# Second expert layer: gates of two hidden tiles in one step, second products after every gate pair, a ring of eight

### What is the reference?

```python
NE, TOPK = (8, 2)
HID = int(8 / 3 * C)                      # 170
flat = _rmsnorm(x, ln2_w).reshape(-1, Cx)
probs = jax.nn.softmax(flat @ router_w.T, axis=-1)
tp, ti = jax.lax.top_k(probs, TOPK)
tp = tp / (jnp.sum(tp, axis=-1, keepdims=True) + 1e-09)
weights = jnp.sum(tp[..., None] * jax.nn.one_hot(ti, NE, dtype=flat.dtype), axis=1)
out = jnp.zeros_like(flat)
for e in range(NE):
    hh = jax.nn.silu(flat @ w1[e].T) * (flat @ w3[e].T)
    out = out + weights[:, e:e + 1] * (hh @ w2[e].T)
return x + out.reshape(Bx, Tx, Cx)
```

### What was edited?

In the silu layer the gate parts of a token stand twice in `G_all`, once in each half of the rows (copied in `gates`), and `spread` likewise. At every odd step PE issues the gate products of that step and of the one before, one on each half of its rows; at even steps it issues none. The first products wait for `up` of two steps earlier, not for `gated`. `sums` are issued from one list, in order, after every gate pair, once the tiles are two steps old; `gated` has eight buffers in place of four. The keeping, turning and adding of a chunk move to later steps. The gelu layer keeps its form.

```diff
@@ -2035,9 +2035,14 @@
                 do(f"val{k}", tt(hit[:, k], hit[:, k], along(best[:, k]), ALU.mult))
             do("both", tt(eq[:], hit[:, 0], hit[:, 1], ALU.add))
             do("gate", tt(gate[:], eq[:], along(rnorm[:]), ALU.mult))
-            split(nc.vector, step, at["gate"], g_s[:, :, 0:E], g_s[:, :, 32:32 + E],
-                  g_s[:, :, 64:64 + E], gate[:], g_rest[:])
-            nc.vector.tensor_copy(g_s[:, :, 96:96 + E], g_s[:, :, 0:E]).then_inc(step, 1)
+            G = 32 if layer else 16
+            split(nc.vector, step, at["gate"], g_s[:, :, 0:E], g_s[:, :, G:G + E],
+                  g_s[:, :, 2 * G:2 * G + E], gate[:], g_rest[:])
+            if layer:
+                nc.vector.tensor_copy(g_s[:, :, 96:96 + E], g_s[:, :, 0:E]).then_inc(step, 1)
+            else:
+                dve.wait_ge(step, at["g_lo"])
+                nc.vector.tensor_copy(g_s[:, :, C:C + 2 * G + E], g_s[:, :, 0:2 * G + E]).then_inc(step, 1)
             for b in range(0, B, 2):
                 need(dve, gates_turned, b + 1)
                 nc.vector.tensor_copy(G_all[:, b * S:(b + 1) * S], p_g[0][:]).then_inc(gates_kept[0], 1)
@@ -2098,6 +2103,7 @@
 def experts(nc, tag, kind, hid, ident, w, X_all, G_all):
 
 
+
     gelu = kind == "gelu"
     hidden = w["w2"].shape[0]
     NK = (hidden + P - 1) // P
@@ -2105,7 +2111,9 @@
     CH = 512
     NCH = B * S // CH
     J = CH // P
-    RG = 4
+    RG = 4 if gelu else 8
+    keep_at = lambda n: 1 if gelu or n % 2 == 0 else 2
+    turn_at = lambda n: keep_at(n) + (1 if gelu else 2)
     RA = 4 if gelu else 2
     uses = [len(range(r, NK, RG)) for r in range(RG)]
     pairs = [list(range(k, min(k + 2, NK))) for k in range(0, NK, 2)]
@@ -2137,7 +2145,8 @@
                                "loaded", "zeroed", "b_split"))
         used = [m.sem(f"used{r}") for r in range(RG)]
         block = m.block()
-        loads = [(spread_raw[k * 32:k * 32 + E, 0:hidden], w["spread"]) for k in range(3)]
+        at_rows = [32 * k for k in range(3)] if gelu else [C * r + 16 * k for r in range(2) for k in range(3)]
+        loads = [(spread_raw[k:k + E, 0:hidden], w["spread"]) for k in at_rows]
         loads.append((w2[:, 0:full, :], w["w2"][0:full * P, :].rearrange("(k p) c -> p k c", p=P)))
         if gelu:
             loads += [(w_in[half(r)].rearrange("c (k n) -> c k n", n=P),
@@ -2178,7 +2187,7 @@
                                              X_all[half(r), n * CH:(n + 1) * CH], start=True, stop=True).then_inc(a_made, 1)
                 else:
                     need(pe, act_done, q - 1)
-                    need(pe, gated_done, q - 1)
+                    need(pe, up_done, q - 1)
                     for r, p in enumerate((p_a, p_b)):
                         nc.tensor.matmul(p[q % 2][:], w_in[half(r), k * P:(k + 1) * P],
                                          X_all[half(r), n * CH:(n + 1) * CH], start=True, stop=True).then_inc(a_made, 1)
@@ -2186,9 +2195,16 @@
             def spread_gate(n, k):
 
                 q = n * NK + k
-                need(pe, gated_done, q - 1)
-                nc.tensor.matmul(p_g[q % 2][:], spread[:, k * P:(k + 1) * P], G_all[:, n * CH:(n + 1) * CH],
-                                 start=True, stop=True).then_inc(g_made, 1)
+                if gelu:
+                    need(pe, gated_done, q - 1)
+                    nc.tensor.matmul(p_g[q % 2][:], spread[:, k * P:(k + 1) * P], G_all[:, n * CH:(n + 1) * CH],
+                                     start=True, stop=True).then_inc(g_made, 1)
+                elif q % 2 == 1:
+                    need(pe, gated_done, q - 1)
+                    for r in range(2):
+                        n, k = divmod(q - 1 + r, NK)
+                        nc.tensor.matmul(p_g[r][:], spread[half(r), k * P:(k + 1) * P],
+                                         G_all[half(r), n * CH:(n + 1) * CH], start=True, stop=True).then_inc(g_made, 1)
 
             def sums(n, pair):
 
@@ -2213,6 +2229,16 @@
 
             def chunk(n):
 
+                if not gelu:
+                    for k in range(NK):
+                        first(n, k)
+                        spread_gate(n, k)
+                        q = n * NK + k
+                        while q % 2 == 1 and due and due[0][0] * NK + due[0][1][-1] <= q - 2:
+                            sums(*due.pop(0))
+                        if k == turn_at(n) and n > 0:
+                            turn(n - 1)
+                    return
                 rest = list(left) if n > 0 else []
                 if rest and NK % 2:
 
@@ -2227,10 +2253,11 @@
                     if k >= 3 and k % 2:
                         sums(n, pairs[(k - 3) // 2])
 
+            due = [(n, pair) for n in range(NCH) for pair in pairs] if not gelu else []
             for n in range(NCH):
                 chunk(n)
-            for pair in left:
-                sums(NCH - 1, pair)
+            for n, pair in due or [(NCH - 1, pair) for pair in left]:
+                sums(n, pair)
             turn(NCH - 1)
 
         @block.scalar
@@ -2254,7 +2281,7 @@
                                              bias=b1[:, k:k + 1]).then_inc(act_done, 1)
                     else:
                         nc.scalar.activation(act_h[:, q % 2, :], p_a[q % RA][:], ACT.Silu).then_inc(act_done, 1)
-                    if k == 1 and n > 0:
+                    if k == keep_at(n) and n > 0:
                         keep(n - 1)
             keep(NCH - 1)
 
@@ -2291,7 +2318,7 @@
                     need(dve, used[k % RG], n * uses[k % RG] + k // RG)
                     nc.vector.tensor_tensor(gated[:, k % RG, :], act_h[:, q % 2, :] if gelu else up[:, q % 2, :],
                                             p_g[q % 2][:], ALU.mult).then_inc(gated_done, 1)
-                    if k == 2 and n > 0:
+                    if k == turn_at(n) + (0 if gelu else 1) and n > 0:
                         add(n - 1)
             add(NCH - 1)
             need(dve, added, NCH)
```

### Where does the old version spend its time?

One profiled execution on the slowest core, in us unless ns is written; L12 is line 12 of the kernel. 1 busy time (PEld: TensorE's weight loads), 2 busy tenths in 40 slices (PEclk: granted clock), 3 DMA queues, 4 the chain that ended last, 5 costly groups with the idle time before them and its releaser, 6 DMA issues. The chain is left out here.

```text
span 3021.8 us, 37301 instructions
## 1 busy us (share of the span) xinstructions
PE 2519.3 (83%) x13462; PEld 960.6 (32%) x13462; DVE 2203.2 (73%) x3293; ACT 1349.7 (45%) x2203; POOL 654.0 (22%) x726
## 2 busy tenths in 40 slices
PE   3233999999999999999999659499289996499997
PEld 3221333333333333333333423132133332422222
DVE  7587899999999999999765344665776663266675
ACT  3211565555555555555555334454244444233332
POOL 1176433333333343330000200000222221100000
PEclk9755999999999999999999679699599997599998
DMA  3132111111111111110000000000000000000001
GB/s 112 29 103 87 57 45 55 46 53 45 54 44 53 46 54 46 50 50 1 1 1 1 1 5 1 1 1 1 4 1 2 1 2 1 16 1 1 1 1 29
DMA packets 50450, 83.30 MB, mean 28 GB/s; under 512 B 23216, under 2 KB 33456, under 8 KB 50272
## 3 DMA queue, kind: packets, MB, share of 16 engines
q0 software_dynamic: 24576, 67.14, 7.5%
q1 hardware_dynamic: 25696, 13.83, 1.7%
HBM read 78.11 MB, written 2.10 MB: 27 GB/s over the span
## 5 line engine op out<-in xcount | busy, mean ns | idle before, releaser
L1658 ACT ACTIVATE l0a_ex<-l0a_p_s 128x512 f32<-128x512 f32 x1024 | 555.9, 595 | 594.6 <-PE l0a_p_s L1522 591.5
L1819 DVE TENSOR_REDUCE l0a_down<-l0a_p_m 128x1 f32<-128x1024 f32 x512 | 624.9, 1221 | 137.6 <-PE l0a_p_m L1505 136.9
L1445 POOL DMA_INDIRECT tkd_patch<-pixels,tk_I_all x512 | 507.1, 990 | 714.0 <-DVE tkd_half L1729 572.3
L1534 PE MATMUL l0a_p_z<-l0a_ex,l0a_V_two 128*64 128x512 f32 x2048 | 552.7, 618 | 0.2 <-ACT l0a_ex L1658 0.2
L1522 PE MATMUL l0a_p_s<-l0a_q_full,l0a_K_two 64*128 64x512 f32 x2048 | 527.4, 593 | 10.1 <-ACT l0a_ex L1658 10.1
L994 DVE TENSOR_REDUCE q1a_part<-q1a_p_r 128x4 f32<-128x512 f32 x288 | 180.6, 685 | 90.8 <-PE q1a_p_r L826 72.1
L1505 PE MATMUL l0a_p_m<-l0a_K_bf,l0a_q_bf 64*128 64x512 bf16 x1024 | 202.8, 393 | 25.9 <-DVE l0a_down L1819 25.9
L2183 PE MATMUL m1e_p_a<-m_X_all,m1e_w_in 64*128 64x512 f32 x352 | 199.4, 646 | 16.5 <-DVE m1e_spread L2266 16.0
L2256 ACT ACTIVATE m1e_act_h<-m1e_p_a 128x512 f32<-128x512 f32 x176 | 105.1, 597 | 238.0 <-PE m1e_p_b L2183 238.0
L1522 PEld LDWEIGHTS l0a_p_s<-l0a_q_full,l0a_K_two 64*128 64x128 f32 x2048 | 198.3, 191 | 35.9 <-ACT l0a_ex L1658 20.8
L934 ACT ACTIVATE q1a_ex<-q1a_p_s 128x1024 f32<-128x1024 f32 (+1 forms) x192 | 145.5, 808 | 138.9 <-PE q1a_p_s L873 138.1
(11 more groups left out here) (415 smaller groups left out, 3460.9 us busy)
## 6 DMA issues: line engine op xcount, KB each, us to landing
tks_patch<-patches SPq DMA_DIRECT2D x8, 1024.0 KB, 5.5
tkd_patch<-pixels,tk_I_all POOLq DMA_INDIRECT x512
l0a_q_full<-l0a_shift SPq DMA_DIRECT2D x128, 4.0 KB
out_tokens<-g_hid SPq DMA_DIRECT2D x1, 2048.0 KB, 11.1
m1e_w_in<-w SPq DMA_DIRECT2D x2, 340.0 KB
q1a_Q_all<-q1a_shift SPq DMA_DIRECT2D x32, 4.0 KB
m1e_w<-w SPq DMA_DIRECT2D x1, 320.0 KB
l1a_q_full<-l1a_shift SPq DMA_DIRECT2D x16, 4.0 KB
```

The source lines that it names most:

```text
L1445: nc.gpsimd.indirect_dma_start(out=patch[r][:, n, :], out_offset=None, in_=d["pixels"], in_offset=bass.IndirectOffsetOnAxis(ap=I_all[:, ta ...
L1534: nc.tensor.matmul(p_z[e * C:(e + 1) * C, :], V_two[:, b % 2, t, :], ex[:, (2 * u + e) % RE, :], start=(t == 0), stop=(t == T - 1)).then_i ...
L1658: nc.scalar.activation(ex[:, c % RE], p_s[c % 3][:], ACT.Exp).then_inc(exp_done, 1)
L1819: reduce(down[i % 2][:, t:t + 1], p_m[:], AX.X, ALU.max, negate=True).then_inc(m_taken, 1)
```

### How long did it take before?

| what | before |
|---|---|
| time, median of 3 (lowest to highest) | 3016.4 us (3013.01 to 3020.96) |
| profiled execution: its own time, span in the profile | 3023.5 us, 3021.8 us |
| whole span: PE busy, DVE busy, ACT busy | 83%, 73%, 45% |
| last expert layer, 2800 to 2900 us: PE, DVE, ACT busy | 100.0, 69.4, 32.2 us |
| the same stretch: granted clock of PE, share of full | 1.00 |
| first gate product of that layer to the last | 2646.6 to 2997.5 us |

### What did the forecast say?

The prediction took PE to bound the kernel where the change acts: 3016.4 us, less 28.2 for gate slots, plus 2.9 outside the loop, gave 2991 us, range 2984 to 3001.

### Faster or slower?

New time over old: 0.9827, so faster.

| | before | after |
|---|---|---|
| time, median of 4 | 3016.6 us (3013.01 to 3020.96) | 2964.47 us (2960.56 to 2968.97) |
| profiled execution: its own time, span | 3023.5, 3021.8 us | 2962.83, 2961.0 us |
| first products of the layer, first to last start | 2644.6 to 2997.0 us: 352.4 | 2633.0 to 2935.6 us: 302.6 |
| a pair: two steps with their sums, start to start, steady | 3.77 us (3.76 by the spacings of the earlier trace rows) | 3.14 us |

The ratio is 0.9827, 95% interval 0.9807 to 0.9847: 1.7% faster, 52 us, about twice the forecast. The last expert layer takes 49.8 us less from its first product to its last.

The account below looks back on a forecast made before the run.

Parts of the forecast that it names:

- PE sets the pace: Silu layer: PE needs 3.76 us for two steps with sums, nothing left between; DVE needs about 2.8 us.
- One gate slot of 0.32 us less in each pair, 28.2 us, and nothing else on PE: PE in the silu layer: two half-row gates run side by side, saving 0.32 us in each of 88 pairs, 28.2 us.
- The moved sums bring nothing by themselves: PE's sums and turns in the silu layer keep their number, so moving them alone gains nothing.
- The wait for the factor alone comes early enough: First products in the silu layer: waiting for `up` alone comes early enough; no cost was given.
- The next gates find their buffers free, by 0.8 us: After a gate pair DVE finishes by about T + 2.6 us, PE by T + 3.4 us, so PE needn't wait.
- 2.9 us outside the loop: Added cost: larger last gates copy (0.28 to about 1.4 us), three more loads about 1.3, final DVE product 0.5.
- The way to the other side, 3040 us by a closed loop through DVE: Half-row gates hold up DVE, each pair a 4.0 us loop against 3.76, giving 3040 us; chance of slower 0.05.

### Why was the prediction right in direction and wrong in size?

**Main cause.** The change gains 52 us (3016.6 to 2964.5 us) because the gate products now use the array in the same form as the first products around them, on halves of 64 rows. With all of the change but the two gates at once (both on the same half of the rows) the layer, from its first to its last first product, took 35.5 us less (352.4 to 316.9 us); letting the two gates of a pair run at once took off the remaining 14.3 us (to 302.6 us). The moved sums, the ring of eight and the earlier wait gained nothing without the form (3020.35 us against 3021.65), but the form needs the earlier wait: with the old one the change gained only about 11 us (ratio 0.9965). The two are needed together, and their shares do not add up. In the old kernel each of the two steps of a pair went from products on 64 rows to a product on 128 rows and back. At each such change the spacings grow, a pass taking 0.53 us in place of 0.43; this is read here as the array running empty before the change and a weight load in the open behind it, and how a change's price divides between the two was not measured. Five changes of form in a pair (two steps and their sums) became two. The price of one can be read from the steady pairs: both gates on all rows, together, leave three changes and 3.47 us; both on one half leave two and 3.35 us; the old order has five and 3.77 us. That is 0.12 to 0.15 us for each. The Trainium skill, TensorEngine Tiling (Array Packing), "Key Properties", states that changing the tiling mode drains the engine, and changing only the tile does not. The trace agrees: the pass before a gate of the other form took 0.53 us until the gate, before one of its own form 0.43 us.

**PE sets the pace.** Right. The layer followed the spacing of PE's instructions except where a wait on DVE held them, and DVE had 21 us in 100 to spare after the change.

**One gate slot of 0.32 us less in each pair, 28.2 us, and nothing else on PE. This is the step that failed.** The prediction took the 1.06 us of a step's first products as a fixed price and let one gate of 0.32 us drop out. The gate slot came as forecast: from gates to sums or next step a pair spent 0.64 us before and 0.31 after. But the four passes of first products, put at 2.12 us before and after, fell to 1.82: they had held the price of the changes of form before and behind each gate, and with neighbours of one form a pass took 0.43 us instead of 0.53. So a pair fell by 0.63 us, not by 0.32. By causes that is 0.21 us for one gate stream and 0.42 us for three changes of form less. Over 88 pairs 0.63 us would be 55.4 us; 49.8 us were seen. Two costs at the chunk ends go against it, by estimates from the rows: once a chunk a pair takes 3.41 us in place of 3.14, because the first products wait for a late `up` (4 us in 16 chunks), and the turning of a chunk adds 1.04 us in place of 0.84, since it now stands behind sums of another form and before stood behind a gate of its own (3 us).

**The moved sums bring nothing by themselves.** Right: with order, ring and wait changed but the old gates, the kernel took 3020.35 us against 3021.65, ratio 0.9998. With the new form they do count: in the old order, with half-row gates and the new wait, the layer took 316.3 us, 13.7 more than with the change, mainly because three steps of each chunk stood alone and took 1.27 us to the next product where a step of a pair takes 1.07 (about 10 us, an estimate).

**The wait for the factor alone comes early enough.** Right, but undervalued. It was weighed as a risk of the change, while it carries most of it: with the old wait put back the kernel took 3009.9 us, 42 us more by the ratios (36 us in the layer), because DVE's `gated` ends 0.28 us later than PE could go on, and with the weight load behind it each pair takes 3.56 us in place of 3.14. In the old kernel it bound nothing, PE being slower. The earlier wait is not quite free: `up` comes late once a chunk.

**The next gates find their buffers free, by 0.8 us.** Right in kind. Since PE got faster than reckoned, the margin in the trace is 0.44 us (DVE ends at 2807.59, the gates start at 2808.03).

**2.9 us outside the loop.** About right: the larger copy of the gates cost 0.6 us, not 1.1 (0.83 us for it against 0.28 before, with what follows it), the loads 1.1 us where 1.3 were reckoned, the end 0.5 us as reckoned, 2.2 us in all. So 49.8 - 2.2 = 47.6 us are accounted for, within the interval of the ratio (46 to 58 us).

**The way to the other side, 3040 us by a closed loop through DVE.** It did not happen. A loop in which PE waits for DVE in every pair appears only with the old wait, at 3.56 us a pair, and even then below the old 3.77 us.

### What carries over to other kernels?

Where products on a part of the rows alternate with products on all rows, count the changes of form, not only the products. Look at the spacing of successive passes: a pass that takes longer before or after a neighbour of another form holds the price of the change, and a product that is brought into its neighbours' form can gain more than leaving it out would seem to. When such a step makes PE faster, check the waits that were idle before; here the same buffer wait was worth nothing in the old kernel and 42 us in the new one. And a loader's or an engine's idle time in a view of waits is not yet time lost: look whether the products behind it start later than elsewhere.

### What did the runs show of the hardware?

A busy PE hid the price of the changes of form: 100.0 us of 100 before, with 388 matmuls, and 99.99 after, with 448. Products on different halves overlap even without being issued as a pair: a gate on one half ran beside a pass on the other (starts at 2804.59 and 2804.58).

A change of form cost 0.12 to 0.15 us at the granted clock 1.00, and the turning of a chunk, on all rows, shows the same once more: behind a gate of its own form it added 0.84 us, behind sums of another form 1.04 us. The weights of a product on one half were loaded while the same half still streamed a pass of the same form (load at 2804.50 under the pass from 2804.46).

The granted clock of a stretch that no change touches differed between executions. The stretch ahead of the layer, in which PE turns the tokens between waits, ran in the profile of before and of after as follows (columns as above):

```profile
2560.00:2600.00 40.00, 28.21 (x182) 25.74 (x184) 8.09 (x3) 15.65 (x16) 7.90 (x2) 0.50 0.01 1
```

```profile
2560.00:2600.00 40.00, 18.28 (x192) 16.80 (x192) 15.72 (x18) 17.93 (x20) 7.90 (x2) 0.67 0.01 1
```

A granted clock of 0.50 is the level of 1.2 GHz; 0.67 is a mixture of 1.2 and 2.4 GHz. In both executions PE had stood for 22 us before it began to turn; the load of the router's weights came last before it went on. The turning matmuls show the two levels:

```profile
L2074 PE MATMUL m1g_p_t<-g_ident,m1g_xt x64: 417/418/477, 2571.8 to 2597.3; 128*128 128x128 f32 x64
```

```profile
L2079 PE MATMUL m1g_p_t<-g_ident,m1g_xt x64: 272/273/472, 2569.5 to 2584.7; 128*128 128x128 f32 x64
```

That is 25.5 against 15.2 us from the first to the last, 10 of the 60.8 us by which the two profiled spans differ. It is not put down to the change: of two variants of the changed kernel that differ from it only in the gates and their layout, one had this stretch at 0.50 (both gates on the same half), the other at 0.67 (both on all rows). Why it differs stays open. Executions of the kernel before lay between 3012 and 3026 us.
